# A decoder layer on eight cores: ScalarE rounds two of three ternary weights, VectorE clips them

## What was changed

For `k` = 1 and 2, ScalarE multiplies a block by the scale and writes it as int16, without a cap; VectorE caps it at both ends in its int16 to bfloat16 pass. The int16 blocks alternate between two buffers. The gate weight (`k` = 0) keeps its two passes on VectorE, the second of them with both caps. ScalarE's pass stands in the list where the `tern` step stands.

```diff
+    act_rounded = sem("act_rounded")
...
+                if kind == "tern" and name[1] > 0:
+
+                    k, q = name[1:]
+                    act.wait_ge(scale_ready, k + 1)
+                    act.wait_ge(ternary_ready, max(terns.after((k, q)) - 2, 4))
+                    act.activation(rounded[q % 2][:], raw[k][q], ACT.Copy, scale=w_scale[:, k:k + 1]).then_inc(act_rounded, 1)
...
                 if kind == "tern":
 
                     k, q = name[1:]
-                    steps_of = rounded[terns.after((k, q)) > 1]
-                    link(dve.tensor_scalar(steps_of[:], raw[k][q], w_scale[:, k:k + 1], 1.0, ALU.mult, ALU.min))
-                    dve.tensor_scalar(ternary[k][q], steps_of[:], -1.0, None, ALU.max).then_inc(ternary_ready, 1)
+                    if k == 0:
+                        steps_of = rounded[terns.after((k, q)) > 1]
+                        link(dve.tensor_scalar(steps_of[:], raw[k][q], w_scale[:, k:k + 1], 1.0, ALU.mult, ALU.min))
+                    else:
+
+                        steps_of = rounded[q % 2]
+                        dve.wait_ge(act_rounded, terns.after((k, q)) - 4)
+                    dve.tensor_scalar(ternary[k][q], steps_of[:], 1.0, -1.0, ALU.min, ALU.max).then_inc(ternary_ready, 1)
                     dve.wait_ge(ternary_ready, terns.after((k, q)))
```

## What the kernel has to compute

```python
def weight_quant(w):
    scale = 1.0 / jnp.clip(jnp.mean(jnp.abs(w)), EPS)
    wq = jnp.clip(jnp.round(w * scale), -1.0, 1.0) / scale
    return w + jax.lax.stop_gradient(wq - w)
...
gate = bitlinear(x, w_gate)
up = bitlinear(x, w_up)
intermediate = jax.nn.silu(gate) * up
return h_bitlinear(intermediate, w_down)
```

## Where the time went without the edit

| | |
|---|---|
| median of 3 runs | 183.69 us (183.67 to 186.02) |
| profiled execution, own time | 186.05 us |
| its span on the slowest core | 184.3 us |
| spans of the eight cores | 176.3 to 184.3 us |
| busy, TensorE matmul | 148.2 us (80%) |
| busy, VectorE | 117.1 us (64%) |
| busy, ScalarE | 91.3 us (50%) |
| chain that ended last, by engine | PE 37%, DMA 22%, DVE 22%, SP's queue 8%, ACT 5% |

### One profiled run, no edit

One profiled execution on the slowest core, in us unless ns is written; L12 is line 12 of the kernel. 1 busy time (PEld: TensorE's weight loads), 2 busy tenths in 40 slices (PEclk: granted clock), 3 DMA queues, 4 the chain that ended last, 5 costly groups with the idle time before them and its releaser, 6 DMA issues.

```text
span 184.3 us, 3386 instructions; the slowest of 8 cores (176.3 to 184.3 us)
## 1 busy us (share of the span) xinstructions
PE 148.2 (80%) x1334; PEld 117.4 (64%) x1334; DVE 117.1 (64%) x219; ACT 91.3 (50%) x149; POOL 16.2 (9%) x27
## 2 busy tenths in 40 slices
PE   7497758982999898119998798889998999977970
PEld 7375536861777766016766646565688999967760
DVE  0233729550476296005999669996777788899981
ACT  3235428556039955402869414456754435775420
POOL 4003279000000000000000000020010000000011
PEclk9999999997599999955899999999999999999996
DMA  6889985899999999999993650083000000000002
GB/s 124 130 218 383 226 285 190 213 227 297 384 196 228 277 229 192 180 223 215 366 310 117 224 235 0 0 327 132 4 0 4 0 5 0 0 4 0 0 19 98
DMA packets 9134, 28.85 MB, mean 157 GB/s; under 512 B 1280, under 2 KB 2560, under 8 KB 7424
## 3 DMA queue, kind: packets, MB, share of 16 engines
q1 hardware_dynamic: 9120, 28.64, 56.0%
HBM read 24.58 MB, written 3.67 MB: 153 GB/s over the span
## 4 chain that ended last, share of the span: by engine, by line
PE 37%; DMA 22%; DVE 22%; SPq 8%; ACT 5%; issue 4%; POOLq 0%; POOL 0%; DVEq 0%
DMA stack<-staged_halves 10%; DMA w_raw<-w_qkv 7%; PE bank L982 6%; DVE rounded L723 5%; DMA staged_halves<-stage 5%; PE bank L1014 4%; PE bank L903 4%; PE bank L953 4%; SPq L393 3%; PE bank L989 3%; PE bank L999 2%; PE bank L905 2%; PE bank L842 2%; PE bank L963 2%; SPq L394 2%
## 5 line engine op out<-in xcount | busy, mean ns | idle before, releaser
L692 DVE TENSOR_REDUCE neg_max<-bank 128x1 f32<-128x512 f32 (+1 forms) x24 | 16.1, 689 | 21.4 <-PE bank L905 20.9
L903 PE MATMUL bank<-stack 96*128 96x256 f32 (+1 forms) x32 | 14.7, 501 | 12.5 <-DMA stack<-staged_halves 12.4
L903 PEld LDWEIGHTS bank<-stack 96*128 96x128 f32 x32 | 8.1, 253 | 14.0 <-issue 13.1
L923 PE MATMUL bank<-stack 128*128 128x256 f32 x64 | 16.1, 349 | 0.5 <-ACT probs_b L576 0.3
L842 PE MATMUL bank<-xT_lo,wqkv_hi 128*128 128x512 f32 (+1 forms) x32 | 12.7, 397 | 3.9 <-DVE wqkv_lo L633 3.9
L576 ACT ACTIVATE probs_a<-bank 128x512 f32<-128x512 f32 x16 | 9.1, 599 | 13.5 <-PE bank L925 13.3
L923 PEld LDWEIGHTS bank<-stack 128*128 128x128 f32 x64 | 10.8, 201 | 4.2 <-issue 2.7
L633 DVE TENSOR_TENSOR wqkv_lo<-w_raw,wqkv_hi 128x1024 fp32r<-128x1024 f32 (+1 forms) x5 | 5.8, 1162 | 11.3 <-ACT wqkv_hi L519 9.5
L576 ACT ACTIVATE probs_b<-bank 128x256 f32<-128x256 f32 x16 | 5.8, 383 | 13.2 <-PE bank L925 13.2
L843 PE MATMUL bank<-xT_hi,wqkv_lo 128*128 128x512 f32 (+1 forms) x32 | 11.4, 356 | 0.0
L844 PE MATMUL bank<-xT_hi,wqkv_hi 128*128 128x512 f32 (+1 forms) x32 | 11.2, 352 | 0.0
(11 more groups left out here) (155 smaller groups left out, 380.1 us busy)
## 6 DMA issues: line engine op xcount, KB each, us to landing
gate_raw<-gate SPq DMA_DIRECT2D x4, 1024.0 KB, 11.5
up_raw<-up SPq DMA_DIRECT2D x4, 1024.0 KB, 14.4
down_raw<-down SPq DMA_DIRECT2D x4, 1024.0 KB, 8.1
staged_halves<-stage SPq DMA_DIRECT2D x8, 384.0 KB, 6.0
w_raw<-w_qkv SPq DMA_DIRECT2D x4, 512.0 KB, 11.4
stack<-staged_halves SPq DMA_DIRECT2D x8, 256.0 KB, 8.2
stack<-staged_halves SPq DMA_DIRECT2D x4, 384.0 KB, 6.7
x_raw<-x_T SPq DMA_DIRECT2D x4, 256.0 KB, 10.2
```

The costliest lines, as they stand in the source:

```text
L692: dve.tensor_reduce(out, value, AX_X, ALU.max, negate=True).then_inc(emptied[bank], 1)
L903: pe.matmul(out[:, i * n:(i + 1) * n], stack[g][0:96, h, s * P:(s + 1) * P], stack[g][0:96, h, Q:Q + n], start=i == 0, stop=False)
L923: pe.matmul(out[:, i * Q:(i + 1) * Q], stack[g][:, j, Q + pos * P:Q + (pos + 1) * P], stack[g][:, j, 0:Q], start=i == 0, stop=False)
```

## On the chip

Slower: a run takes 5.5% more time than it did.

The changed kernel takes 195.16 us (median of 4 runs, 194.06 to 198.86) against 184.31 us before (median of 4): a ratio of 1.0553, 95% interval 1.0432 to 1.0674. It is slower. The profiled execution took 196.0 us, with a span of 194.2 us on its slowest core.

The account below looks back on a forecast made before the run. VectorE was taken to carry most of the chain of waits in the w_up and w_down stretches, with TensorE nearly gapless between. Sum: 183.7 + 4.5 (w_up) + 4.2 (w_down) = 192.4 us, range 188.0 to 196.0.

Parts of the forecast that it names:

- The price of a pass: Rounding one 128x2048 block: 1.90 us on ScalarE, replacing a VectorE pass of about 1.29 us; the 0.70 us clip stays.
- The first block of w_up: First w_up rounding, behind an exponential starting at 108.99: the residual add moves from 109.89 to 111.97, 2.1 us later.
- The rest of the w_up stretch: Other three w_up passes: second residual add 4.1 us late, then exponentials held back by w_down's absolute sum; 4.5 us taken.
- The w_down stretch: 149 to 165 us: first block costs 0.9 us, second 1.6 more, row maxima end 3.9 late, transposes some 4.2 late.
- Nothing is given back in between: Between the w_up and w_down stretches TensorE runs nearly without gaps, so a loss is not given back later.
- The strongest other side: Delays fall into TensorE's waits, only VectorE's shorter queue counts: roughly 6 us gone, about 178 us; faster by over 2%: 0.05.

## Review

### Why the prediction came out as it did

The main cause of the measured slowdown, a ratio of 1.0553, is where the roundings stand in ScalarE's order: ahead of exponentials and copies that TensorE waits for, and behind idle time that they can't use. Two stretches of the kernel are compared. The stretch of w_up runs from VectorE's sum of w_up to the second tile's cross-attention add, the stretch of w_down from VectorE's sum of w_down to the end; the change made them 6.8 and 4.9 us longer in the median of the cores. With w_up alone on ScalarE, its four passes moved in that order, two into the idle time ahead of the exponentials and one into a later wait, with nothing else changed, took the stretch of w_up from 38.70 back to 31.86 us (32.07 before), and the ratio from 1.0412 to 1.0165; what keeps that ratio above 1 stays open, and for w_down no such move was run. Eight such passes that nobody reads, added to the kernel before, gave a ratio of 1.0579 and 9.0 of the 11.7 us that the change adds in the two stretches. The second cause is TensorE's clock, which fell behind the waits so made: across the cores of one execution of the change, the stretch of w_up grew by 3.9 us where the clock stayed full and by up to 7.6 where it fell.

The forecast was 192.4 us, in a range of 188.0 to 196.0, and 195.16 were measured. Step by step:

- **The price of a pass.** It was taken as 1.90 us, from ScalarE's sum of absolute values over a block of the same size; the roundings measured 1.99 to 2.02. So the eight passes together were under 1 us longer than forecast. The Trainium skill, page "ScalarE: Activation LUTs", section "What ACT_TABLE_LOAD costs", states that a scale or bias read from a 128x1 operand adds about 93 ns to an instruction with immediate ones, and the trace agrees: 1.99 for the rounding, which reads its scale so, against 1.90.
- **The first block of w_up.** The forecast put the residual add behind it 2.98 us after the exponential that stands ahead of the first rounding on ScalarE (111.97 - 108.99). The trace has 3.03 (111.24 - 108.21). This step held.
- **The rest of the w_up stretch.** 4.1 us for the second residual add and 4.5 for the whole stretch were forecast. In a repeat of the change, on a core whose clock stayed full, the add came 3.7 us late (20.28 us behind the sum of w_up, 16.54 before) and the stretch grew by 3.9. In the median core of the first execution it grew by 6.8. The step that failed is here: the sum priced ScalarE's delay as time that TensorE waits and then goes on at its old pace. The trace shows that on most cores it goes on at half its clock for a while: on the slowest core the granted clock was 0.50 behind the wait of 2.39 us, and the cross-attention products took 5.07 us instead of 3.60. In the repeat the stretch took 35.95 us on the cores without a fall, 37.51 with one fall and 38.81 to 39.70 with two. The Trainium skill, page "TensorE: Matmul & The Clock Gate", section "What's actually happening", states that the clock of the array follows how busy TensorE has lately been; the trace of the slowest core agrees, 1.00 ahead of the wait and 0.50 behind it. The forecast had no term for the clock.
- **The w_down stretch.** Forecast: the first block 0.9 us late, the row maxima of the first tile 3.9 and the transposes behind them 4.2. Measured from the sum of w_down on the slowest core: the first block 0.9 late (5.66 us against 4.74), the row scale behind the maxima 4.4 (22.60 against 18.24); to the end of the span 4.9 in the median core. The mechanism held, and the term was 0.7 short. Here, too, the clock stood at 0.52 behind a wait of 3.31 us. One reading was off without changing the sum: that VectorE carries most of the chain of waits in both stretches. In the kernel before it carries that of w_up from 109.89 us on, but that of w_down only from 157.82 on, 7 of the 16 us from 149 to 165; TensorE carries the part ahead.
- **Nothing is given back in between.** It held: 11.55 us between the two stretches in every kernel, and with only w_up or only w_down rounded by ScalarE the loss was 6.6 or 5.1 us in that weight's own stretch and nothing in the other.
- **The strongest other side,** that the delays fall into waits of TensorE and the relief of VectorE counts, for 178 us. The trace shows the relieved time as idle time: VectorE lost 9.9 us of work and stood 19.9 us waiting for roundings.

The two terms were 2.3 us (6.8 - 4.5) and 0.7 us (4.9 - 4.2) short, 3.0 together; the time was 2.8 us above the forecast. That the two agree so well is in part luck: the stretches add 11.7 us where the medians of the times differ by 10.9, and the kernel before has a median of 184.31 us where the forecast set out from 183.7. That the clock makes up the difference is shown for the first stretch, where a core without a fall of the clock lies below the forecast term (3.9 against 4.5, so that term was also somewhat high for what it counted). For the second it is shown in part: from the row scale of the first tile to the end the change took 0.5 to 0.9 us more than the kernel before, and the changed kernel with TensorE's waits filled, whose clock stayed full, took no more than the kernel before.

### What to carry to other kernels

Equal busy shares of two engines say nothing on which should do a pass. An engine that takes its work in order can fill the idle time in front of an instruction only with work that stands ahead of that instruction in its order: look for the instruction in front of which the idle time stands, and place the new pass ahead of it. Where the delay makes TensorE wait, add a term for work at half clock behind the wait, and look at every core, since in one execution the same order of work cost some of them 3.9 us and others 7.6.

### What the runs showed of the hardware

The same wait of TensorE, 2.39 us in the same instructions of one execution, was followed by a fall of the granted clock to 0.50 on one core and by none on another; the stretch of w_up ranged from 35.95 to 39.70 us across the eight cores, while in the kernel before it was 32.06 to 32.08 on all of them. A product of two float32 operands of 128x128 ran as two instructions, and 18 of them took 4.18 us at the full clock. VectorE's pass from int16 to bfloat16 over 128x2048 took 0.69 us with one cap and with both.
